# One operand in PSUM for the long VectorE instructions of the spline sweeps

### What does this kernel compute?

```python
z = jnp.einsum('ni,kio->nko', x, W).reshape(N * K, Fout)
gathered = z[col[:, None] * K + idx]          # 8 corners of each edge's spline cell
msg = jnp.einsum('es,eso->eo', basis, gathered)
out = jax.ops.segment_sum(msg, row, num_segments=N)
```

### Which lines change?

The weights of a chunk are first copied into PSUM, and the multiplies read them there. The first two products go to a PSUM tile (`near`), the other two stay in the ring buffer; each add then takes one operand from PSUM and one from SBUF. The add of the two sums is split in two halves, one of which stays in PSUM, so that the last add too has one operand in each. One VectorE copy with its wait is new in each chunk. The two PSUM tiles together take 16 KB of each partition in the first sweep.

```diff
                 msg = [sb(st, f"msg{b}", [P, ch, fo]) for b in range(2)]
+                near = ps(st, "near_corners", [P, ch, 2, 2, fo])
+                wgt8 = ps(st, "wgt8", [P, 512])[:, 0:ch * 8].rearrange("p (j s) -> p j s", s=8)
...
+                    v.tensor_copy(wgt8, w8[:, bass.ds(col, ch), :]).then_inc(dve_step, 1)
+                    v.wait_ge(dve_step, 1)
+                    v.sem_inc(dve_step, -1)
+                    acc = [near[:, :, n, :, :] for n in range(2)]
                     for n, (w0, step) in enumerate(first):
-                        wgt = w8[:, bass.ds(col, ch), w0:w0 + step + 1:step].unsqueeze(3).to_broadcast([P, ch, 2, fo])
-                        last = v.tensor_tensor(pair[n], pair[n], wgt, ALU.mult)
+                        wgt = wgt8[:, :, w0:w0 + step + 1:step].unsqueeze(3).to_broadcast([P, ch, 2, fo])
+                        last = v.tensor_tensor(acc[n] if n < 2 else pair[n], pair[n], wgt, ALU.mult)
                     last.then_inc(dve_step, 1)
                     v.wait_ge(dve_step, 1)
                     v.sem_inc(dve_step, -1)
-                    v.tensor_tensor(pair[0], pair[0], pair[2], ALU.add)
-                    v.tensor_tensor(pair[1], pair[1], pair[3], ALU.add).then_inc(dve_step, 1)
-                    v.wait_ge(dve_step, 1)
-                    v.sem_inc(dve_step, -1)
-                    v.tensor_tensor(pair[0], pair[0], pair[1], ALU.add).then_inc(dve_step, 1)
+                    v.tensor_tensor(acc[0], acc[0], pair[2], ALU.add)
+                    v.tensor_tensor(pair[3], acc[1], pair[3], ALU.add).then_inc(dve_step, 1)
+                    v.wait_ge(dve_step, 1)
+                    v.sem_inc(dve_step, -1)
+                    v.tensor_tensor(acc[0][:, :, 0, :], acc[0][:, :, 0, :], pair[3][:, :, 0, :], ALU.add)
+                    v.tensor_tensor(pair[3][:, :, 1, :], acc[0][:, :, 1, :], pair[3][:, :, 1, :], ALU.add).then_inc(dve_step, 1)
...
-                    v.tensor_tensor(msg[b][:, :, :], pair[0][:, :, 0, :], pair[0][:, :, 1, :], ALU.add).then_inc(dve_step, 1)
+                    v.tensor_tensor(msg[b][:, :, :], acc[0][:, :, 0, :], pair[3][:, :, 1, :], ALU.add).then_inc(dve_step, 1)
```

### What does the profiler show before the change?

The page is one execution under the profiler, slowest core; times in us unless marked ns, Lnnn a source line. Parts: engine busy times, 40 slices in busy tenths (PEclk is TensorE's granted clock), DMA queues, the critical chain, the costliest instruction groups (busy, mean ns, idle before and its releaser), DMA issues. The chain is left out here.

```text
span 16564.3 us, 70617 instructions
## 1 busy us (share of the span) xinstructions
PE 2582.2 (16%) x10688; PEld 1582.0 (10%) x10688; DVE 6534.5 (39%) x15691; ACT 1478.1 (9%) x2293; POOL 9199.5 (56%) x8352
## 2 busy tenths in 40 slices
PE   0000044200026800000100000010010010000687
PEld 0000022000013500000000000010010010000444
DVE  2544733378002356666511145522222235665111
ACT  0000033100002300000000000001101102332000
POOL 0567155578671077777567767757747745553000
PEclk9999977555558955555555555555555555555799
DMA  4000034111014655555300045511111113221699
GB/s 208 2 3 3 28 151 155 72 55 78 8 39 185 267 154 168 167 168 167 112 6 1 1 133 167 165 23 34 34 23 36 32 20 66 80 79 59 220 374 370
DMA packets 625958, 1702.53 MB, mean 103 GB/s; under 512 B 315632, under 2 KB 355992, under 8 KB 609367
## 3 DMA queue, kind: packets, MB, share of 16 engines
q0 software_dynamic: 342896, 613.23, 15.2%
q1 hardware_dynamic: 212294, 647.23, 10.9%
q10 hardware_dynamic: 70560, 439.97, 6.5%
HBM read 1020.16 MB, written 679.66 MB: 103 GB/s over the span
## 5 line engine op out<-in xcount | busy, mean ns | idle before, releaser
L1616 POOL DMA_INDIRECT ring<-tab_gat,at x2352 | 2352.9, 1000 | 1122.9 <-issue 772.6
L558 POOL DMA_INDIRECT sorted<-rows,at x1568 | 1624.6, 1036 | 1755.0 <-POOLq L556 1280.5
L621 POOL DMA_INDIRECT ring<-z_stn,at x1568 | 1783.2, 1137 | 1260.2 <-POOLq L618 752.0
L956 POOL DMA_INDIRECT adj<-val_a,at_a x784 | 1231.3, 1571 | 399.4 <-issue 267.8
L1396 PE MATMUL planes<-wsb,turned 128*128 128x384 f32 (+2 forms) x2940 | 1222.6, 573 | 884.9 <-issue 527.4
L1536 DVE TENSOR_TENSOR ring<-ring,w 128x1792 f32<-128x1792 f32 x336 | 658.4, 2021 | 1412.9 <-DVEq L653 804.3
L621 POOL DMA_INDIRECT ring<-z_conv,at x784 | 892.7, 1139 | 315.6 <-issue 252.8
L519 DVE SCALAR_TENSOR_TENSOR junk<-iota,digit,nxt 128x64 f32<-128x64 f32 (+1 forms) x1568 | 476.9, 304 | 1388.8 <-DVEq L524 633.7
L621 POOL DMA_INDIRECT ring<-tab_t,at x784 | 821.7, 1048 | 316.2 <-issue 260.7
L751 PE MATMUL acc<-tail,hot 128*128 128x49 f32 (+4 forms) x588 | 148.4, 438 | 4998.8 <-PEq L749 4814.4
L1123 PE MATMUL acc<-tile,parts 128*96 128x448 f16 (+1 forms) x3430 | 725.6, 360 | 257.6 <-DVE parts L1047 139.9
(11 more groups left out here) (396 smaller groups left out, 6066.5 us busy)
## 6 DMA issues: line engine op xcount, KB each, us to landing
tile<-adj SPq DMA_DIRECT2D x490, 784.0 KB, 21.4
z_stn<-block ACTq DMA_DIRECT2D x245, 800.0 KB
z_conv<-block ACTq DMA_DIRECT2D x196, 800.0 KB
run_gat<-out_rows SPq DMA_DIRECT2D x56, 1596.0 KB
adj<-zero ACTq DMA_DIRECT2D x49, 1568.0 KB, 39.3
run_basis<-bas SPq DMA_DIRECT2D x14, 3584.0 KB
ring<-tab_gat,at POOLq DMA_INDIRECT x2352
run_gat<-out_rows SPq DMA_DIRECT2D x56, 672.0 KB
```

The lines of the kernel that those rows point to most:

```text
L558: g.indirect_dma_start(out=dest, out_offset=bass.IndirectOffsetOnAxis(ap=at[b][:, k:k + 1], axis=0), in_=rows[b][:, k, :], in_offset=None) ...
L621: g.indirect_dma_start(out=view(bufs[b], k), out_offset=None, in_=table, in_offset=bass.IndirectOffsetOnAxis(ap=at[n][b][:, k:k + 1], axis ...
L956: g.indirect_dma_start(out=adj, out_offset=bass.IndirectOffsetOnAxis(ap=at_a[:, k:k + 1], axis=0), in_=val_a[:, k:k + 1], in_offset=None). ...
L1616: g.indirect_dma_start(out=ring[b][:, k, :], out_offset=None, in_=tab_gat, in_offset=bass.IndirectOffsetOnAxis(ap=at[b][:, k:k + 1], axis= ...
```

### How long did it take before?

| what | value |
|---|---|
| time, median of 3 runs | 16573.63 us (16572.63 to 16583.95) |
| the profiled execution: its time, its span | 16566.0 us, 16564.3 us |
| GpSimd busy (POOL) | 9199.5 us, 56% of the span |
| VectorE busy (DVE) | 6534.5 us, 39% |
| TensorE busy (PE) | 2582.2 us, 16% |
| gathers of the first spline sweep, L621 from `z_stn` | first starts at 5829.1 us, last at 8124.3 us |
| gathers of the second, L621 from `z_conv` | 9608.9 us to 10755.8 us |

### Faster or slower?

Run time went up by 2.6%.

The changed kernel takes 17015.8 us (median of 9 runs) against 16573.1 us before: ratio 1.0256, 95% interval 1.0236 to 1.0276. It is slower, where a gain of 433 us was forecast.

The account below looks back on a forecast made before the run. GpSimd, issuing 28 row gathers a chunk, was taken to set the pace in both spline sweeps. Gather lengthening of 301 + 152 = 453 us, less some 20 us that stays: 16573.6 - 433 = about 16140 us, range 16100 to 16250.

Parts of the forecast that it names:

- a gain of 433 us: Whole kernel: 453 us of gather lengthening in both spline sweeps, less some 20 us; 16573.6 us to about 16140 us.
- A gather is held up by long VectorE instructions with two SBUF operands: Both spline sweeps: a gather takes 0.94 us with VectorE's long instructions idle, 1.63 us under the four multiplies.
- 301 and 152: First and second spline sweep: us of gather time above 0.945 us a gather, all on the path.
- A multiply with PSUM weights may be slower: First sweep: VectorE grows to some 37 us a chunk and sets its pace; about 340 us won, 16230 us; no chance given.
- Nearly all of the 453 us: Both spline sweeps: 301 and 152 us of gather lengthening nearly all go, since nothing else holds up a sweep's end.
- what stays: Both spline sweeps: some 20 us left for short waits that the change does not remove.
- the forecast pace: Spline sweeps with gathers no longer held up: chunks of 35.1 us, as the expectation for one scan a chunk put it.
- VectorE idles 14 us of 40: Spline sweeps: the added weight copy with its wait and split add cost well under 1 us a chunk on idle VectorE.
- The strongest way to the other side: Spline sweeps: engines still collide with one SBUF operand, gathers stay at 1.63 us; about 16590 us; slower overall had chance 0.03.
- the 40.4 of the forecast: Spline sweeps before the change: chunks follow each other every 40.4 us, VectorE working 26.3 us of that.

Follow-up runs that it names:

- gathers 1.65 us apart: The changed kernel with a small GpSimd memset and a wait for it behind every second gather of the spline sweeps; 16857.5 us, ratio 1.0273 to the kernel before.

### Why was the prediction wrong?

The main cause: with the long VectorE instructions out of their way, the gathers come every 1.25 us without a break, and after some 30 us of that VectorE's scans, the short instructions that make the running sums, start only every 0.70 or 1.40 us instead of every 0.16. The 64 scans that close a chunk of the first sweep then take 52 to 55 us instead of 10.2 in nearly every second chunk, the ring buffers come free late, and GpSimd, which sets the pace, waits 705 us longer in this sweep, where its gathers won 296. That the unbroken gathers are the cause is shown from both sides: with the change kept and a small GpSimd memset with its wait behind every fourth gather (mean spacing 1.46 us) the scans are at 10.2 us and the kernel takes 0.9984 of the time before (0.9971 to 0.9996) instead of 1.0256; and with everything in SBUF and the weighing of the corners left out, so that the gathers come at 1.25 us in bursts, the scans wait 1699 us in all with no PSUM operand in the sweeps.

Point by point:

- A gather is held up by long VectorE instructions with two SBUF operands, and one operand in PSUM frees it: right. Mean durations went from 1137 and 1139 ns to 949 and 951, busy time by 296 and 147 us, where 301 and 152 were forecast. The Trainium skill, SBUF — State Buffer, section "Who interferes with whom", says that a VectorE instruction with two SBUF inputs contends with a GpSimd instruction that reads SBUF, and one with at most one SBUF input, outside the modes that use two ports, does not. The traces of before and after agree, with the numbers just given.
- A multiply with PSUM weights may be slower, so that VectorE's own work sets the pace: it is not. The multiplies take 2.0 us each as before; so the 1.86 us per 1000 elements of a multiply in the attention stage, whose weights are in PSUM too, have another reason.
- Nearly all of the 453 us by which long VectorE instructions lengthen the gathers is won, 433 us after what stays, since nothing else holds up the end of a sweep: this step failed. It took the spacing of 1.25 us, which the kernel before had in stretches of 21 to 28 us between VectorE's long instructions, for one that can go on. In place of the gain the first sweep, from its first gather to its last copy, took 444 us longer and the second 16 us. With a single scan a chunk, so that VectorE hardly issued short instructions, the forecast pace held at first (35.7 us for each of chunks 2 to 9); then the gathers themselves were held, and over a whole sweep they came to 1.38 and 1.36 us each, 38.7 and 38.1 us for the 28 of a chunk. The kernel before took 41.1 and 41.2 us, so by this run only about 2.5 x 56 + 3.1 x 28, some 230 us, was there to be won, and only without the scans; 183 us were measured.
- VectorE idles 14 us of 40, so what is added there costs nothing: in the changed kernel's chunks with quick scans that work takes 26.8 us with the added copy and split add, so those cost next to nothing indeed. But the idle time was taken as safe with VectorE's own work at 26.3 us a chunk. From first multiply to last copy that became some 70 us in nearly every second chunk, and the growth is waiting between the scans, not in the instructions that were changed.
- The strongest way to the other side that was named, gathers still stopped with one operand in SBUF and 16590 us, is not what happened. The right one was not named: the stalls that the change removes were spacing the gathers out to 1.47 us on the mean (41.1 us for 28; the 40.4 of the forecast was read from one chunk), and the quick scans depended on that.

What path is crowded stays open. It is counted by gathers or their rows, not by bytes: with rows of 768 instead of 1792 bytes the DMA queue's share fell from 46.8 to 22.1%, and the kernel still took 1.0247 of before. It does not need a second long SBUF operand in the scans: with one of the two that every scan had there (the flags that say where a running sum goes on) copied to PSUM, the kernel took 1.0256. One hint: a gather steps its semaphore 16 times, 25,088 steps in the first sweep. Counted in the traces, 24,875 of them are on record with gathers 1.65 us apart, 23,100 with a pause behind every fourth, but 12,023 in the kernel before, 5,412 in the changed one and 3,527 with one scan a chunk. So such records go missing where gathers come 1.25 us apart in long stretches, and the recording of events may be the path itself. It is no more than a hint: the kernel before, with gathers as far apart on the mean as with the pauses (1.47 us), lost half of them and had quick scans. The Trainium skill, NOTIFIC — the notification-queue block, section 7.1, says that this block's internal pipeline holds its producers back rather than lose a record, and that this could throttle an engine; no run here shows that it does. All times here, those of the result too, are of executions of which the span and the granted clock were recorded, and none was taken without. So whether the change loses in an execution that records nothing is not shown.

### What carries over to other kernels?

When a stall is removed on the engine that sets the pace, ask how long the faster pace has been seen to last, and what it feeds: a pace that held for stretches of 25 us did not hold for a sweep. Look for the engine with the many short instructions and read its time per instruction under the burst; "issue" in front of instructions that have no wait between them, at even distances, was the mark of it here. And before giving up a change like this, try the spacing alone: one small wait behind every fourth gather took it from 2.6% slower to level, though not to a gain.

### What was not expected of the hardware?

- VectorE's scans, once crowded, mostly come at multiples of 0.70 us (977 of the changed kernel's scans 1.4 us behind the one before, 199 at 0.7 us), and in the stretch shown go on so for some 5 us behind the last gather.
- The crowding does not lengthen the scans: 245 ns on the mean against 241 before. It shows as idle time only. With one scan a chunk it is the gathers that are held, after nine chunks: their mean goes from 946 to some 1040 ns, and they then come 1.40 us apart on the mean, as the crowded scans mostly do.
- Under VectorE's multiplies with an operand in PSUM gathers take 0.95 us, where they took 1.63 us with both operands in SBUF; nothing of the lengthening is left.
